# Longer unrolled loops in the score and attention stages, and one Gelu burst per expert step

### What is the reference?

```python
# second residual: xn = layernorm(x), M = 12500 nodes, D = 256, 4 heads, 4 experts
h = (xn @ W_gat).reshape(M, HEADS, NUM_EXPERTS)
src = concatenate([edge_index[0], loops]); dst = concatenate([edge_index[1], loops])
a_src = (h * att_src).sum(-1); a_dst = (h * att_dst).sum(-1)
e = leaky_relu(a_src[src] + a_dst[dst], 0.2)
e_max = segment_max(e, dst)
ee = exp(e - e_max[dst])
alpha = ee / (segment_sum(ee, dst)[dst] + 1e-16)
agg = segment_sum(h[src] * alpha[:, :, None], dst).reshape(M, 16) + b_gat
scores = layernorm(agg, ln_gamma, ln_beta).reshape(M, HEADS, NUM_EXPERTS).mean(1)
topk_s, topk_i = top_k(scores, 2); w = softmax(topk_s)
for ei in range(4):
    g = where(topk_i == ei, w, 0.0).sum(-1)
    hh = gelu(xn @ W1[ei] + b1[ei], approximate=False)      # 256 -> 512
    out = out + g[..., None] * (hh @ W2[ei] + b2[ei])       # 512 -> 256
```

### Which lines change?

Both stages now lay out 48 groups in a loop. In the attention the four Gelu activations of an expert step, which ScalarE did two at a time in the first and second of three groups, are all done in the second group. The expert's hidden values in PSUM (`h_ps`) get a second bank in the attention; the bank comes from `edge_ps`, which now has one instead of two, so that the matmuls that fetch the keys of group j wait until VectorE has read those of group j-1 (before: j-2). In the score stage `h_ps` had two banks already, and its Gelu calls stay as they were.

```diff
--- before.py
+++ after.py
@@ -1209,7 +1209,7 @@
     NC = s.chunks
     groups = NC // GROUP
     HALF = GROUP // 2
-    LOOP = 12
+    LOOP = 48
     UNITS = 2
     TURNS = 4
     HIGH, LOW = 8, 16
@@ -1438,7 +1438,7 @@
     NC = s.chunks
     groups = NC // GROUP
     TURNS = 4
-    LOOP = 24
+    LOOP = 48
     ONES = 8
     KEYS = 2 * HEADS
     PARTS_OF_STEP = 3
@@ -1484,7 +1484,7 @@
         t1 = flat[:, 3616:3616 + 2 * NT].rearrange("p (k t) -> p k t", k=2)
         T_left = flat[:, 0:NT * KEYS].rearrange("p (t f) -> p t f", t=NT)
         one_ps = ps("one_ps", [P, 2, GROUP, P], BF16)
-        edge_ps = ps("edge_ps", [P, 2, GROUP, 64], F32)
+        edge_ps = ps("edge_ps", [P, GROUP, 64], F32)
         sum_ps = ps("sum_ps", [P, 2, GROUP, 64], F32)
 
 
@@ -1541,8 +1541,8 @@
 
             def body(step, slot, i):
                 part = expert_part(step, slot, i)
-                if part and part[3] < 2:
-                    experts.activate(act, part[0], 0, weights, 0, 2 * part[3], 2 * part[3] + 2)
+                if part and part[3] == 1:
+                    experts.activate(act, part[0], 0, weights, 0)
                 if due(step, groups):
                     act.wait_ge(coded_t, step + 1)
                     wait(act, fetched, step - 1)
@@ -1581,9 +1581,9 @@
                 if due(j, groups):
                     tiles = tiles_of(nc, pe, mybir.EngineType.PE, chunk_tile, j)
                     pe.wait_ge(copied_t, j + 1)
-                    wait(pe, read, j - 1)
+                    wait(pe, read, j)
                     for g in range(GROUP):
-                        last = pe.matmul(edge_ps[:, k % 2, g, 0:PARTS * KEYS], one_t[:, k % 2, g],
+                        last = pe.matmul(edge_ps[:, g, 0:PARTS * KEYS], one_t[:, k % 2, g],
                                          T_parts[:, bass.ds(tiles[g], 1), :].rearrange("p a f -> p (a f)"),
                                          start=True, stop=True)
                     last.then_inc(fetched, 1)
@@ -1637,7 +1637,7 @@
             def body(step, slot, i):
                 at, turn = step - 3, (slot - 3) % 2
                 if due(at, groups):
-                    parts = edge_ps[:, turn, :, 0:PARTS * KEYS].rearrange("p g (k w) -> p g w k", k=PARTS)
+                    parts = edge_ps[:, :, 0:PARTS * KEYS].rearrange("p g (k w) -> p g w k", k=PARTS)
                     dve.wait_ge(fetched, at + 1)
                     wait(dve, shifted, at)
                     dve.tensor_reduce(keys[:], parts, AX.X, ALU.add).then_inc(read, 1)
@@ -1766,7 +1766,7 @@
         self.ut = sb("ut", [P, 2, 2, self.TOK], F32)
         self.y = sb("y", [P, y_rounds, self.PAIR, per_step * D], F32)
         self.hid = sb("hid", [P, rounds, self.FO, self.TOK], F32)
-        self.h_ps = ps("h_ps", [P, rounds, 2, self.TOK], F32)
+        self.h_ps = ps("h_ps", [P, 2, 2, self.TOK], F32)
         self.y_ps = ps("y_ps", [P, rounds, self.PAIR, D], F32)
         self.ut_in = [sem("ut_in0"), sem("ut_in1")]
         self.stored = [sem(f"stored{k}") for k in range(y_rounds)]
@@ -1785,20 +1785,19 @@
 
         f, half = n // 2, n % 2
         if n % 4 == 0:
-            wait(pe, self.active, q * self.FO + f + 2 - 2 * self.rounds)
-        last = pe.matmul(self.h_ps[:, f // 2 % self.rounds, f % 2], weights.w1[:, k, half, f * P:(f + 1) * P],
+            wait(pe, self.active, q * self.FO + f - 2)
+        last = pe.matmul(self.h_ps[:, f // 2, f % 2], weights.w1[:, k, half, f * P:(f + 1) * P],
                          self.ut[:, slot, half], start=(half == 0), stop=(half == 1))
         if n % 4 == 3:
             last.then_inc(self.hidden, 2)
 
-    def activate(self, act, q, odd, weights, k, first=0, last=FO):
-
-        if first == 0:
-            wait(act, self.mixed, q + 1 - self.rounds)
-        for f in range(first, last):
+    def activate(self, act, q, odd, weights, k):
+
+        wait(act, self.mixed, q + 1 - self.rounds)
+        for f in range(self.FO):
             if f % 2 == 0:
                 act.wait_ge(self.hidden, q * self.FO + f + 2)
-            act.activation(self.hid[:, odd, f], self.h_ps[:, f // 2 % self.rounds, f % 2], ACT.Gelu,
+            act.activation(self.hid[:, odd, f], self.h_ps[:, f // 2, f % 2], ACT.Gelu,
                            bias=weights.b1c[:, k * self.FO + f:k * self.FO + f + 1]).then_inc(self.active, 1)
 
     def mix(self, pe, q, odd, weights, k, n):
```

### What does the profiler show before the change?

One profiled execution on the slowest core, in us unless ns is written; L12 is line 12 of the kernel. 1 busy time (PEld: TensorE's weight loads), 2 busy tenths in 40 slices (PEclk: granted clock), 3 DMA queues, 4 the chain that ended last, 5 costly groups with the idle time before them and its releaser, 6 DMA issues. The chain is left out here.

```text
span 7672.5 us, 127596 instructions
## 1 busy us (share of the span) xinstructions
PE 5307.9 (69%) x35607; PEld 3859.2 (50%) x35608; DVE 4531.2 (59%) x11073; ACT 1572.3 (20%) x3478; POOL 4358.5 (57%) x5208
## 2 busy tenths in 40 slices
PE   1787888784265565565555466999999999888840
PEld 1786666663144444444444353555555555477730
DVE  3967777553755555555555464555555555565567
ACT  0002333332000000000000011222222222288840
POOL 0003888786477777777777604555555555366640
PEclk9999888665677767777777667998998999899965
DMA  1001222112533333333333773111111113611128
GB/s 44 0 0 53 63 63 62 61 58 69 160 104 103 104 104 104 104 104 103 104 104 104 81 210 58 37 36 30 36 36 30 35 36 30 32 41 39 41 90 326
DMA packets 356004, 574.45 MB, mean 75 GB/s; under 512 B 100018, under 2 KB 259248, under 8 KB 347162
## 3 DMA queue, kind: packets, MB, share of 16 engines
q0 software_dynamic: 153984, 270.69, 17.1%
q1 hardware_dynamic: 123828, 236.42, 9.4%
q10 hardware_dynamic: 77922, 64.19, 2.6%
HBM read 458.15 MB, written 112.87 MB: 74 GB/s over the span
## 5 line engine op out<-in xcount | busy, mean ns | idle before, releaser
L983 POOL DMA_INDIRECT ns_got<-xs_d,ns_index x1880 | 1803.9, 960 | 695.1 <-issue 555.6
L1006 PE MATMUL ns_part<-ns_got,ns_spread 128*128 128x256 f32 x3760 | 1371.4, 543 | 1168.5 <-DMA ns_got<-xs_d,ns_index 1014.2
L1006 PEld LDWEIGHTS ns_part<-ns_got,ns_spread 128*128 128x128 f32 x3760 | 1044.2, 285 | 1495.4 <-issue 1234.3
L1288 POOL DMA_INDIRECT am_got<-tab_d,am_index x1192 | 1140.2, 957 | 1095.4 <-ACT am_index L1303 761.9
L1028 DVE TENSOR_TENSOR agg<-agg,ns_part 128x256 f32 x1880 | 792.0, 421 | 1113.2 <-PE ns_part L1006 1001.8
L1413 DVE TENSOR_REDUCE am_most<-am_spread 128x4 f32<-128x512 f32 x1192 | 803.9, 690 | 840.8 <-PE am_spread L1349 710.8
L1789 PE MATMUL ex_h_ps<-ex_ut,ex_w 128*128 128x256 f32 x2368 | 750.3, 445 | 0.0
L1810 PE MATMUL ex_y_ps<-ex_w,ex_hid 128*128 128x256 f32 x2368 | 702.5, 421 | 0.6 <-ACT ex_hid L1801 0.6
L722 POOL DMA_INDIRECT rec_gnn<-g_grains,g_index x468 | 578.9, 1237 | 215.2 <-issue 142.3
L1349 PE MATMUL am_spread<-am_side_t,am_head 36*128 36x512 bf16 x1192 | 487.8, 409 | 119.3 <-DVE am_most L1413 119.3
L1789 PEld LDWEIGHTS ex_h_ps<-ex_ut,ex_w 128*128 128x128 f32 x2368 | 447.6, 210 | 192.9 <-issue 148.9
(11 more groups left out here) (333 smaller groups left out, 8107.1 us busy)
## 6 DMA issues: line engine op xcount, KB each, us to landing
co_y<-y_d SPq DMA_DIRECT2D x14, 3584.0 KB, 13.9
g_keys<-bucket_gnn SPq DMA_DIRECT2D x52, 792.0 KB
y_d<-ex_y SPq DMA_DIRECT2D x49, 768.0 KB, 4.3
ns_got<-xs_d,ns_index POOLq DMA_INDIRECT x1880, 2.8
g_keys<-bucket_gat SPq DMA_DIRECT2D x32, 792.0 KB
am_got<-tab_d,am_index POOLq DMA_INDIRECT x1192, 2.4
xs_d<-sl_out ACTq DMA_DIRECT2D x14, 896.0 KB, 6.2
x_d<-rt_x ACTq DMA_DIRECT2D x14, 896.0 KB, 6.3
```

The costliest lines, as they stand in the source:

```text
L983: pool.indirect_dma_start(got[:, slot, g], None, xs_d, bass.IndirectOffsetOnAxis(ap=index[:, slot, g:g + 1], axis=0)).then_inc(gathered[sl ...
L1006: pe.matmul(part[:, g, 0:D], spread[:, slot % 2, g], got[:, slot, g], start=True, stop=True).then_inc(multiplied, 1)
L1288: pool.indirect_dma_start(got[:, slot, g, 0:TABW], None, tab_d, bass.IndirectOffsetOnAxis(ap=index[:, slot, g:g + 1], axis=0)).then_inc(ga ...
```

### How long did it take before?

| what | value |
|---|---|
| time, median of three runs | 7677.07 us |
| the profiled execution | 7674.31 us |
| its span in the profile | 7672.5 us |
| busy share of the span: PE, DVE, ACT, POOL | 69%, 59%, 20%, 57% |
| score stage, 5500 to 6500 us: PE, DVE, ACT, POOL busy | 936.62, 545.48, 217.62, 563.34 us of 1000 |
| its granted TensorE clock | 0.91 |
| attention, 7120 to 7200 us: PE, DVE, ACT, POOL busy | 69.06, 49.01, 68.95, 51.25 us of 80 |
| its granted TensorE clock | 0.96 |

### Faster or slower?

The kernel now needs 1.5% less time.

The kernel after takes 7558.91 us (median of four runs, 7549.73 to 7573.2) against 7677.57 us for the kernel before in the same comparison: a ratio of 0.9846, with a 95% interval of 0.9818 to 0.9873, or 119 us less. The forecast was 7605 us with a range of 7555 to 7650. The profiled execution after has a span of 7571.4 us, 101 us less than the one before.

A forecast was written before the change was run, and what follows sets the result against it. The prediction took PE's own work as the attention's floor, limiting the gain there to PE's waits of 82.5 us, with PE 94% busy in the score stage. 50 - 5 + 20 + 7 = 72 us off 7677 gave 7605 us, range 7555 to 7650.

The forecast's parts named there:

- nine fewer returns in the score stage: Score stage: eleven returns to the loop's start become two; nine fewer save at most 27 us, counted as 20.
- The step on the Gelu burst: Attention: halved Gelu bursts save 94 table loads, about 120 us of ACT; PE's waits limit the gain, 50 us counted.
- The step that counted some 5 us lost for the single bank of keys: Attention: PE waits for the previous group's read, but VectorE is busy 49 of 80 us and reads first; 5 us lost.
- The prediction's strongest rival: Attention: chain to the keys' read exceeds one PE step, stalling PE about 2 us in 48 steps; 7700 us, slower 0.07.
- The 7 us for fewer returns in the attention: Attention: five returns to the loop's start become two, at 2.5 us each, saving about 7 us.

### Why was the prediction right, and where its sum was wrong?

The direction and the range held (forecast 7605 us, range 7555 to 7650, measured 7558.91 against 7677.57 for the kernel before). But the gain is 119 us where 72 were forecast, and the time lies only 4 us above the lower end of the range. The total hid two errors of opposite sign: the score stage gave 66 us in the trace, and 101 us when its loop alone was changed, where 20 were counted, and the attention gave 31 where 50 - 5 + 7 = 52 were counted. That the time fell inside the range is in part luck.

**The main cause of the outcome is the score stage, above all its groups that became straight code.** (Straight code is laid out one after the other ahead of the loop, as a loop's first pass is.) The longer score loop alone took the kernel from 7681.03 to 7580.33 us, or 101 us. (With the 31 us of the Gelu burst below that makes 132 us, against 119 us measured for both together; the intervals of the two are 18 and 12 us to either side.) A kernel that kept the loop of 12 groups and only laid out the first 48 as straight code took 7637.14 us against 7683.32: 46 us, and in the trace the groups 12 to 48 went from 482 to 436 us, while the ones behind them gained nothing. The remaining half comes with the 96 groups still in the loop. Whether it is the fewer returns to the loop's start is not settled. With 24 groups in the loop, 24 groups with one return took 327.6 us, as long as 24 groups with two returns in the kernel before, but TensorE's branch back took 3.4 us in that loop instead of 0.21 us, so a return is not the same thing in the two kernels.

**The step that failed first: that nine fewer returns in the score stage are worth at most 27 us, of which 20 were counted.** It took VectorE's issue wait of 3.0 us per return for the whole price of the loop. (It also read eleven returns that become two, and five that become two in the attention; the traces have ten and four that become one. The differences, nine and three, are right.) Two things were missing. First, within the loop every third group also makes TensorE idle 1.86 us where straight code costs 1.19 us, because VectorE comes later to its reductions: its sequencer works out addresses in registers, and its read of eight tile numbers takes 2.19 us instead of 1.82, for a reason that is not shown. The loop's size decides how many groups escape that (48 instead of 12). Second, behind stops such as those of 1.86 and 2.69 us TensorE was granted half its clock, and four matmuls took 2.07 us instead of 1.13. Over groups 12 to 48 the granted clock rose from 0.93 to 0.98. The two weigh about the same: over the whole score stage TensorE's idle time fell from 128 to 94 us and its busy time from 1855 to 1824 us. That the 20 us were also capped by TensorE's being 94% busy was no protection, as part of that busy time was itself work at half the clock. With the longer loop on VectorE alone the kernel took 7602.73 us, 78 of the 101 us, so most of the effect comes through that engine, as the prediction had it; some 22 us more needed the longer loop on the other engines.

**The step on the Gelu burst was right in mechanism, too high in size.** Table loads to and from Gelu fell from 94 each to 48 each at 1283 ns, as counted, and TensorE's waits for the hidden values and message parts fell from 47.4 and 36.5 us to 2.2 and 1.0, more than the 50 us counted. The Trainium skill, "ScalarE: Activation LUTs", section "What ACT_TABLE_LOAD costs", gives about 1283 ns too, and this trace agrees. But the attention as a whole went only from 685 to 654 us. The burst with its moved bank and no longer loops measured 7649.75 us against 7681.03, 31 us, where the forecast counted 50 - 5 = 45; the attention in its trace was 20 us shorter.

**The step that counted some 5 us lost for the single bank of keys failed.** It weighed the wait alone, and the rows of waits do show only 12.8 us of TensorE waiting for that read. The cost was in busy time: the fetches of the keys went from 66.8 to 133.2 us, because TensorE's sequencer, held at the wait, could no longer work out the eight addresses ahead, and the matmuls started 124 ns apart instead of 25. The prediction argued that VectorE reads first in its step; but VectorE's step before was itself held by ScalarE. In the step looked at, ScalarE's Gelu, copy and table load ran until 7053.25 us and only then its Exp; VectorE went on at 7053.74 and came to the read at 7054.88. With the fetch moved behind the expert's matmuls, same bank and same wait, the fetches fell to 60.3 us, the attention to 603 us, and the kernel to 7510.88 us. So the place of the fetch cost about 48 us. The prediction's strongest rival was this very chain, through ScalarE and VectorE to the read, priced at about 2 us in each of 48 expert steps, or 96 us: it came true at half its size, and did not turn the result.

**The 7 us for fewer returns in the attention were not there by themselves.** The longer attention loop alone measured a ratio of 1.0003 (7674.8 us): groups 24 to 48, which became straight, took 118.9 us instead of 112.6, and the groups behind gained 10 us. Together with the burst there was a gain: the attention took 654.1 us with the longer loop and 664.9 without. Why straight code is slower there without the burst, and faster in the score stage, is open.

### What carries over to other kernels?

A loop's price is not only its returns: where a sequencer stands on the critical path, each group in the loop pays for register arithmetic that straight code has as constants, and when that lengthens a stop of TensorE (here from 1.19 to 1.86 us), work at half the clock can follow. So look at groups of the first pass and of the loop side by side before pricing an unroll. And look at each engine's branch in the loop of the new size: here TensorE's went from 0.21 to 3.4 us between 12 and 24 groups. When a buffer loses its second slot, look at what the sequencer did ahead during the slack, not only at the wait: move the instruction that waits to a later place in the step if it has register work behind it. And when the same matmuls with the same mean have twice the busy time, they start further apart: that is a loss which the rows of waits hardly show.

### What did the hardware show that was not expected?

- A return to the loop's start can wait for code. In the score stage VectorE needed 2.7 to 3.1 us from its branch to its next instruction, in each of ten returns, and each time a DMA of the queues marked "instruction" started 1.0 to 1.3 us behind the branch. TensorE's branch at the end of the same loop took 0.21 us, without such a DMA; in loops of 24 and 48 groups, and in the attention's, it took 3.3 to 4.1 us, each time with a 16 KB transfer of an instruction queue 0.9 to 1.6 us behind it. The Trainium skill, "Runtime: NRT & Kernel Launch", section "Instruction fetch mechanics", says that a taken branch to code outside the fetched window has to fetch it before execution goes on. The traces here agree with that.
- In straight code TensorE mostly stopped for about 1.2 us each third group and mostly kept its clock; in the loop it stopped for 1.86 us and the clock mostly fell to 1.2 GHz. In the score stages of the kernels before and after together, a fall followed within 5 us on 4 of 23 stops of 0.5 to 1.3 us, and on 70 of 81 stops above 1.7 us. In groups 12 to 36 of the kernel after no fall is recorded at all, but the same straight code had 3 and 6 there in two other traces, against 7 to 10 in the loop of 12.
- One register instruction with its weight load and matmul took 124 ns when nothing was queued, five times the 25 ns at which the matmuls followed each other when the arithmetic was done ahead.
